# A GRU with a projection on one core: r and z sums of steps 0 and 1 begun in PSUM, from biases and x's product by halves of the weights

### Which function is being tuned?

```python
# x: (B=32, T=32, D=256); h starts as cond_2048 (32, 256)
def cell(h, x_t):
    gi = x_t @ W_ih + b_ih            # 256 -> 3*256
    gh = h @ W_hh + b_hh
    r = sigmoid(i_r + h_r)
    z = sigmoid(i_z + h_z)
    n = tanh(i_n + r * h_n)
    return (1 - z) * n + z * h        # the new h, kept for every t
scale = mean(abs(weight))
w = clip(round(weight / (scale + 1e-10)), -1, 1) * scale
out = x + hs @ w.T + bias
```

### What was edited?

For steps 0 and 1 the r and z sums start in PSUM without a trip over VectorE and ScalarE. TensorE writes both biases straight into step 0's sums of r and z (and b_hh into that of n); VectorE copies them out as `gate_bias`, from which ScalarE writes step 1's sums. x's product of steps 0 and 1 is added to these by halves of W_ih: the first halves of both steps, then the second halves (`direct_product`). Only x's part of n, 64 columns instead of 192, still goes by another bank and VectorE. Two of six early clearing matmuls are gone, one of them after x's product of step 0. The loads change too: h0 goes ahead of the biases, W_hh's z part is split between the queues, x comes in two halves, and w_out, the second x and the output bias no longer wait for W_ih's first half. Last, an alignment puts the first TensorE instruction at slot 96 of a block of 256 slots.

```diff
-WARM = 1
-BIAS_BANK = 1, 1
+DIRECT = 2
+FETCH, FIRST_SLOT = 256, 96
...
-            load_x(0, 0)
+            def load_first_x(part, signal):
+                steps = slice(part * GROUP // 2, (part + 1) * GROUP // 2)
+                sp.dma_start(x_in[:, steps, :, :].rearrange("p t c b -> p (t c b)"),
+                             xT[:, part * GROUP // 2 * BW:(part + 1) * GROUP // 2 * BW]).then_inc(signal, 16)
+            load_first_x(0, s_x[0])
             sp.dma_start(wi[:, 0].rearrange("p j n -> p (j n)"), w_ih[:, 0, :]).then_inc(s_wi[0], 16)
             sp.dma_start(wh[:, 0].rearrange("p j n -> p (j n)"), w_hh[:, 0, :]).then_inc(s_wh[0], 16)
-            sp.wait_ge(s_wi[0], 16)
+            sp.dma_start(wh_z[:, 0].rearrange("p j n -> p (j n)"), w_hz[:, 0, :]).then_inc(s_wz[0], 16)
+            load_first_x(1, s_xb)
             sp.dma_start(wt[:, :, :], w_out).then_inc(s_wo, 16)
             load_x(1, 1)
             sp.dma_start(out_bias[:, :], b_out.to_broadcast([P, D])).then_inc(s_obias, 16)
...
+            act.dma_start(h_init[:, :], h0).then_inc(s_h0, 16)
             act.dma_start(bias_row[:, :], gate_biases.rearrange("j a n -> a (j n)")).then_inc(s_bias, 16)
-            act.dma_start(h_init[:, :], h0).then_inc(s_h0, 16)
             act.dma_start(wi[:, 1].rearrange("p j n -> p (j n)"), w_ih[:, 1, :]).then_inc(s_wi[1], 16)
             act.dma_start(wh[:, 1].rearrange("p j n -> p (j n)"), w_hh[:, 1, :]).then_inc(s_wh[1], 16)
-            act.dma_start(wh_z[:, :].rearrange("p c j n -> p c (j n)"), w_hz).then_inc(s_wz, 16)
+            act.dma_start(wh_z[:, 1].rearrange("p j n -> p (j n)"), w_hz[:, 1, :]).then_inc(s_wz[1], 16)
             act.wait_ge(s_const, 1)
...
-                if not peeled(t, T - 1):
+                if not (known_below(t, DIRECT - 1) or peeled(t, T - 1)):
                     act.wait_ge(s_inputs, t + 2)
-                    if not known_below(t, 1):
-                        act.wait_ge(s_u, t)
+                    act.wait_ge(s_u, t)
                     seed(s + 1)
...
-            act.wait_ge(s_flags, 6)
-            act.wait_ge(s_inputs, 1)
-            seed(0)
+            act.wait_ge(s_flags, 4)
+            act.wait_ge(s_gbias, 2)
+            act.activation(ps_sums[1], gate_bias[:, 1:, :], ACT.Copy).then_inc(s_seed, 1)
             for t in range(RING):
...
-                if s % GROUP == 0:
+                if peeled(t, GROUP // 2):
+                    pe.wait_ge(s_xb, 16)
+                elif s % GROUP == 0:
                     pe.wait_ge(s_x[s // GROUP % 2], 16 * (rounds + 1))
-                if not known_below(t, 2):
+                if peeled(t, 2):
+                    pe.wait_ge(s_inputs, 1)
+                else:
                     pe.wait_ge(s_inputs, t)
                 for c in range(HALVES):
-                    if known_below(t, 1):
-                        pe.wait_ge(s_wi[c], 16)
                     done = tiles(input_bank(t), x_in[:, s % RING, c, :], wi[:, c], 0, GATES * BW,
                                  start=c == 0, stop=c == 1, seeded=False)
                 done.then_inc(s_gi, 1)
+            def direct_product(t, parts):
+                for c in parts:
+                    if t == 0:
+                        pe.wait_ge(s_wi[c], 16)
+                    x = x_in[:, t, c, :]
+                    tiles(ps_r[t], x, wi[:, c], BW, 2 * BW)
+                    tiles(ps_z[t], x, wi[:, c], 2 * BW, 3 * BW)
+                    done = tiles(input_bank(t)[:, 0:BW], x, wi[:, c], 0, BW, start=t > 0 and c == 0, stop=c == 1)
+                    if c == HALVES - 1:
+                        done.then_inc(s_gi, 1)
             def hidden_product(t, s):
                 old = hT_init[:, :, :] if known_below(t, 1) else hT[:, :, (s - 1) % RING, :]
...
                     pe.wait_ge(s_hT, HALVES * t + c + 1)
                     if known_below(t, 1):
                         pe.wait_ge(s_wh[c], 16)
-                    if c == 0:
-                        pe.wait_ge(s_seed, t + 1)
+                    if c == 0 and not known_below(t, 1):
+                        pe.wait_ge(s_seed, t)
                     done = tiles(ps_r[s % 2], old[:, c], wh[:, c], BW, 2 * BW)
                 done.then_inc(s_rp, 1)
                 for c in range(HALVES):
                     done = tiles(ps_n[s % 2], old[:, c], wh[:, c], 0, BW)
                 done.then_inc(s_rn, 1)
-                if known_below(t, 1):
-                    pe.wait_ge(s_wz, 16)
                 for c in range(HALVES):
+                    if known_below(t, 1):
+                        pe.wait_ge(s_wz[c], 16)
                     done = tiles(ps_z[s % 2], old[:, c], wh_z[:, c], 0, BW)
                 done.then_inc(s_zp, 1)
...
-            def spread_biases():
+            def spread(bank, first, start=False):
                 for j in range(BLOCKS):
-                    done = pe.matmul(ps_biases[j * B:(j + 1) * B, :], ones[0:1, 0:B],
-                                     bias_row[0:1, j * BIASES:(j + 1) * BIASES], start=True, stop=True,
-                                     tile_position=(0, j * B), skip_group_check=True)
-                done.then_inc(s_biasp, 1)
+                    at = j * BIASES + first * BW
+                    done = pe.matmul(bank[j * B:(j + 1) * B, :], ones[0:1, 0:B], bias_row[0:1, at:at + BW],
+                                     start=start, stop=True, tile_position=(0, j * B), skip_group_check=True)
+                return done
             def keep_warm():
                 pe.matmul(ps_y, zeros[:, 0:P], zeros[:, :], start=True, stop=True, skip_group_check=True)
+            pe.addr_align(FETCH, offset=FIRST_SLOT, max_nops=0)
             pe.wait_ge(s_const, 1)
-            for i, gates in enumerate(ps_gates):
-                for k in range(GATES):
-                    if (i, k) != BIAS_BANK:
-                        set_flags(gates[:, k, :])
+            set_flags(ps_gates[0][:, GATES - 1, :])
+            set_flags(ps_gates[1][:, GATES - 1, :])
+            set_flags(ps_r[1])
+            set_flags(ps_z[1])
             pe.wait_ge(s_const, 2)
             pe.wait_ge(s_bias, 16)
-            spread_biases()
-            for _ in range(WARM):
-                keep_warm()
-            input_product(0, 0, 0)
-            pe.wait_ge(s_spread, 1)
-            set_flags(ps_gates[BIAS_BANK[0]][:, BIAS_BANK[1], :])
-            input_product(1, 1, 0)
+            for side in (0, GATES):
+                spread(ps_r[0], side + 1, start=side == 0)
+                spread(ps_z[0], side + 2, start=side == 0)
+            spread(ps_n[0], GATES).then_inc(s_biasp, 1)
+            spread(ps_in[:, 0:BW], 0, start=True).then_inc(s_biasp, 1)
+            keep_warm()
+            pe.wait_ge(s_gbias, 2)
+            pe.wait_ge(s_x[0], 16)
+            direct_product(0, (0,))
+            pe.wait_ge(s_seed, 1)
+            direct_product(1, (0,))
+            direct_product(0, (1,))
+            direct_product(1, (1,))
             for t in range(FLAG_STEP + 1):
...
                 dve.wait_ge(s_gi, t + 1)
-                if not known_below(t, 2):
-                    dve.wait_ge(s_seed, t - 1)
+                if peeled(t, 0):
+                    dve.tensor_copy(inputs[:, s % 2, 0, :, 1], input_bank(t)[:, 0:BW]).then_inc(s_inputs, 1)
+                    return
+                if peeled(t, 1):
+                    dve.tensor_tensor(inputs[:, s % 2, 0, :, 1], input_bank(t)[:, 0:BW], gate_bias[:, 0, :],
+                                      ALU.add).then_inc(s_inputs, 1)
+                    return
+                if not peeled(t, 2):
+                    dve.wait_ge(s_seed, t - 2)
                 dve.tensor_tensor(inputs[:, s % 2, 0:GATES, :, 1], input_bank(t).rearrange("p (g e) -> p g e", g=GATES),
-                                  gate_bias[:, :, :], ALU.add).then_inc(s_inputs, 1)
+                                  gate_bias[:, 0:GATES, :], ALU.add).then_inc(s_inputs, 1)
...
+                if known_below(t, DIRECT):
+                    dve.wait_ge(s_inputs, t + 1)
                 dve.wait_ge(s_rn, 2 * (t + 1))
...
-            dve.tensor_copy(biases[:, :, :, :].rearrange("p i g e -> p (i g e)"), ps_biases).then_inc(s_spread, 1)
-            dve.wait_ge(s_spread, 1)
-            dve.tensor_tensor(gate_bias[:, 1:3, :], biases[:, 0, 1:3, :], biases[:, 1, 1:3, :], ALU.add).then_inc(s_gbias, 1)
-            dve.tensor_copy(gate_bias[:, 0, :], biases[:, 0, 0, :]).then_inc(s_gbias, 1)
+            dve.tensor_copy(gate_bias[:, 1:, :], ps_sums[0]).then_inc(s_gbias, 1)
+            dve.wait_ge(s_biasp, 2)
+            dve.tensor_copy(gate_bias[:, 0, :], ps_in[:, 0:BW]).then_inc(s_gbias, 1)
+            dve.wait_ge(s_gbias, 1)
             for i in range(2):
-                dve.tensor_copy(inputs[:, i, GATES, :, 1], biases[:, 1, 0, :]).then_inc(s_gbias, 1)
-            dve.wait_ge(s_gbias, 4)
+                dve.tensor_copy(inputs[:, i, GATES, :, 1], gate_bias[:, GATES, :]).then_inc(s_gbias, 1)
```

(10 more changed lines are left out.)

### What does the profiler show before the change?

How to read it: one execution, slowest core, us unless ns; L and a number is a source line. 1 busy time by engine, 2 the same in 40 slices (tenths; PEclk the granted TensorE clock), 3 DMA queues, 4 the chain that set the end, 5 groups by cost and what they waited for, 6 DMA issues and landing times.

```text
span 81.6 us, 5188 instructions
## 1 busy us (share of the span) xinstructions
PE 67.6 (83%) x2130; PEld 44.9 (55%) x2130; DVE 61.2 (75%) x319; ACT 38.0 (47%) x172; POOL 0.2 (0%) x4
## 2 busy tenths in 40 slices
PE   4999978978997799679977997799878997797640
PEld 4722656656565466456555664566556655565510
DVE  2043187999997789888898889788988797779760
ACT  0420175555456445644465556555564446444600
POOL 0000000000000000000000000000000000000000
PEclk9999999999999999999999999999999999999999
DMA  0899300400025000500051005000422001100202
GB/s 23 205 384 402 97 8 0 137 0 12 0 77 155 5 8 11 183 8 0 0 160 37 0 0 164 29 0 0 124 74 59 0 13 66 57 0 8 68 2 63
DMA packets 4986, 5.38 MB, mean 66 GB/s; under 512 B 1037, under 2 KB 4205, under 8 KB 4974
## 3 DMA queue, kind: packets, MB, share of 16 engines
q1 hardware_dynamic: 4396, 4.26, 17.2%
q10 hardware_dynamic: 578, 0.96, 3.2%
HBM read 4.17 MB, written 1.05 MB: 64 GB/s over the span
## 4 chain that ended last, share of the span: by engine, by line
PE 45%; DVE 35%; DMA 7%; ACT 5%; issue 3%; ACTq 1%
PE ps_gates L284 23%; DVE n_pre L435 11%; PE ps_in L284 11%; PE ps_y L321 9%; DVE states L449 9%; DMA wi<-w_ih 7%; DVE addends L442 6%; ACT inputs L243 5%; DVE hT L452 4%; PE ps_y L284 2%; DVE inputs L417 2%; DVE wt L482 1%; DVE w_delta L479 1%; DVE w_ternary L474 1%; PE ps_gates L334 1%
## 5 line engine op out<-in xcount | busy, mean ns | idle before, releaser
L284 PE MATMUL ps_gates<-wh,hT 128*32 128x64 f32 x992 | 21.3, 224 | 9.6 <-DVE hT L452 9.2
L284 PEld LDWEIGHTS ps_gates<-wh,hT 128*32 128x32 f32 x992 | 16.1, 109 | 20.5 <-DVE hT L452 17.8
L284 PE MATMUL ps_in<-wi,x_in 128*32 128x192 f32 x496 | 26.7, 332 | 0.1
L435 DVE TENSOR_TENSOR_SCAN n_pre<-ps_gates,inputs 128x64 f32<-128x64 f32 x64 | 15.1, 277 | 9.5 <-ACT inputs L243 8.3
L243 ACT ACTIVATE inputs<-ps_gates 128x64 f32<-128x64 f32 x32 | 7.4, 233 | 24.8 <-PE ps_gates L284 24.8
L284 PEld LDWEIGHTS ps_in<-wi,x_in 128*32 128x32 f32 x496 | 13.7, 111 | 3.4 <-DMA wi<-w_ih 0.8
L449 DVE TENSOR_TENSOR_SCAN states<-factors,addends 128x64 f32<-128x64 f32 x64 | 15.2, 279 | 0.0
L248 ACT ACTIVATE addends<-n_pre 128x32 f32<-128x32 f32 x64 | 13.3, 233 | 0.6 <-DVE n_pre L435 0.4
L236 ACT ACTIVATE ps_gates<-inputs 128x192 f32<-128x192 f32 x32 | 10.8, 337 | 4.2 <-PE ps_gates L334 4.2
L284 PE MATMUL ps_gates<-wh_z,hT 128*32 128x64 f32 x496 | 12.6, 219 | 0.0
L417 DVE TENSOR_TENSOR inputs<-ps_in,gate_bias 128x192 f32<-128x192 f32 x31 | 10.6, 341 | 1.4 <-PE ps_in L284 1.4
(11 more groups left out here) (45 smaller groups left out, 21.0 us busy)
## 6 DMA issues: line engine op xcount, KB each, us to landing
x_in<-xT SPq DMA_DIRECT2D x8, 128.0 KB, 2.5
x_res<-x_rows SPq DMA_DIRECT2D x8, 128.0 KB, 2.3
y_rows<-y SPq DMA_DIRECT2D x7, 128.0 KB
wi<-w_ih SPq DMA_DIRECT2D x1, 384.0 KB, 3.8
wi<-w_ih ACTq DMA_DIRECT2D x1, 384.0 KB, 5.4
wh<-w_hh SPq DMA_DIRECT2D x1, 256.0 KB, 5.2
wh<-w_hh ACTq DMA_DIRECT2D x1, 256.0 KB, 5.4
wh_z<-w_hz ACTq DMA_DIRECT2D x1, 256.0 KB, 5.6
```

The lines of the kernel that those rows point to most:

```text
L284: done = pe.matmul(bank[j * B:(j + 1) * B, :], stationary, w[:, j, c0:c1], start=start, stop=stop, tile_position=(0, j * B), skip_group_ch ...
L435: dve.tensor_tensor_scan(n_pre[:, half, :].rearrange("p e k -> p (e k)"), ps_gates[s % 2][:, GATES - 1, c * BW:(c + 1) * BW], inputs[:, s ...
```

### How fast was the old version?

| what | us |
|---|---|
| time, median of 3 runs (lowest to highest) | 84.14 (83.44 to 84.20) |
| time of the profiled execution | 83.53 |
| span of the profiled execution | 81.6 |
| TensorE matmuls busy | 67.6 (83%) |
| TensorE weight loads busy | 44.9 (55%) |
| VectorE busy | 61.2 (75%) |
| ScalarE busy | 38.0 (47%) |

### What happened to the run time?

The kernel now needs 3.5% more time.

The changed kernel takes 86.84 us (median of 4 runs, 86.71 to 87.09) against 84.08 us of the kernel before beside it: a ratio of 1.0348, 95% interval 1.029 to 1.0406, slower by 2.8 us.

The account below looks back on a forecast made before the run. The prediction took the chain to wait for W_ih's second half, then run on TensorE alone to step 0's r sum, with later steps hanging on it. 84.14 - 1.9 + 0.3 = 82.5 us, range 81.5 to 83.6 us.

Parts of the forecast that it names:

- what the new prologue brings: Ahead of step 0, from the landing of W_ih's second half: about 1.4 us of TensorE work instead of 3.3.
- 1.9 less 0.3: Ahead of step 0: 1.9 us gained, 0.3 us taken off for bias spreading, VectorE copies and possibly later W_hh.
- the 1.0 to 1.2 us allowed: Second halves of both steps' x products: 48 records, 0.8 us at later steps' pace, 0.2 to 0.4 us more here.
- what is won ahead of step 0 comes off the end: Steps after 0: each hangs on step 0's h, so what is taken from the 3.3 us shortens the total.
- the strongest way to slower: TensorE's instruction fetches at other places: 28 steps lose 0.1 us each, giving 85.3 us; slower by over 1%: 0.06.

### Why was the prediction wrong?

**Right: what the new prologue brings.** It was forecast that behind the landing of W_ih's second half only small products would be left, and that step 0's r would come some 1.6 us earlier (1.9 less 0.3). Measured: its sigmoid starts at 8.96 instead of 10.53 us, 1.57 us earlier. The 48 records of the second halves took 1.28 us (7.19 to 8.47), a little more than the 1.0 to 1.2 us allowed. That the size fits is in part luck. W_ih's second half, issued at 1.73 us, landed 4.7 us later, at 6.43, ahead of the 7.14 us of before, in spite of the loads put beside it: 0.71 us that weren't forecast. From its landing to step 0's sigmoid it took 2.53 us instead of 3.39, so that the work behind the landing gave 0.86 us and not 1.6. TensorE still had first halves to do until 0.76 us after the landing, where the prediction had them end just after it. W_hh's second half was no later than before: 5.2 us from issue to landing, before 5.4.

**Wrong: that what is won ahead of step 0 comes off the end.** The prediction took the steps behind it as they were. But TensorE's program arrives in blocks (packets of 16 KB in the trace, with stops 255 to 257 records apart), and the change put 201 more records ahead of step 0's product of h (315 instead of 114) and moved the program's start. TensorE then stood still six times between 10.37 and 35.28 us with its operands ready, until a block had come. Steps 1 to 11 so lost 4.8 us against the same steps before, which turns a lead of 1.57 us into a lag of 3.2 us at step 31 of the profiled executions; the times differ by 2.8 us. That is the main cause of the measured outcome. That the program's supply makes the stops is shown by the transfers, as every stop ends 2.4 to 2.8 us after the last 16 KB transfer began, and by runs that kept all the work and moved only the program: with the alignment taken out the kernel took 84.76 us, a ratio to before of 1.014 instead of 1.035, and with the first instruction at slot 119 instead of 96 it took 85.48 us (ratio 1.022), with every stop up to 40 us gone but the first, which grew to 1.89 us. Without the alignment the steps still lost 2.7 us of the 4.8, so that the place at slot 96 is not all of it.

**Named and undervalued: the strongest way to slower.** The prediction had named the instruction fetches at other places, as 0.1 us in each of 28 steps and 85.3 us, and put 0.06 on slower. The kind was right, the form not: a few stops of 0.3 to 0.9 us in the chain of work that ended last, in the first pass over the code, none once the loop's code was there. The trace of before had the means to see it: one 16 KB transfer for about every two steps (4.0 to 4.7 us), and the end of the block ahead passed by TensorE only 2.9 to 3.3 us after its start (by the count of records from its gap at 27.86 us, an estimate). The changed kernel's stops show that 2.4 to 2.8 us of this are needed, which leaves a spare of under 1 us.

**Why the first stop comes.** In the changed kernel TensorE passes the end of the first block, by the count of records, at 6.12 us, while the weights still come, and the next block's transfer starts at 8.87 us, as the loads run out (the windows of the trace show 267 GB/s from 8 to 9 us and none from 9 to 10). Before, the end was passed at 10.57 us by the same count, after the loads, and the transfer started 0.95 us later. With w_out, the second x and the output bias held back until W_hh had landed, the transfer started at 7.28 us, the first stop went from the chain, and the kernel took 85.49 us (ratio 1.026, 1.017 to 1.035, which doesn't stand clear of the changed kernel's 1.035). So the loads had held the transfer back; the prediction had looked at what they do to the weights alone.

**What a block's end costs.** Up to 0.91 us of the chain in the changed kernel; in the kernel before, at the ends that the count gives, no stop in the chain, and a gap of 0.10 us in the weight loads at one of them.

**What stays open.** Why the later blocks stay late. With the first stop gone they still came late. With five idle VectorE copies in steps 1 to 3 the kernel took 87.31 us: the pauses held the steps up by 0.87 us and the stops shrank by 0.7, so that pausing gained nothing. The kernel before, put at the same places of its blocks, had no stops at all (it took 85.50 us, for a late landing of W_ih), so the places alone don't make them either. In the kernel before, the next transfer started 1.0 to 1.4 us after a block's end; in the changed one it started 2.2 to 2.6 us after it behind most of the stops, which with the 2.4 us to use is more than the 4.2 us of two steps. The traces show where the transfers start: in all eight kernels each of the 47 of 16 KB between 10 and 40 us starts close to a point where TensorE's program waits for another engine, 40 of them in the last eight weight-load records of a step's work or in the pause behind it, the other 7 in the last six of the product of h or right behind it. So a block's end that lies far ahead of such a point may get its next block late. That the wait sets the start wasn't tested. No variant kept the whole lead: the best, with those loads held back and the first instruction at slot 119, took 84.26 us, 1.1% over before.

### What carries over to other kernels?

Instructions are a load too: here one 16 KB transfer of 0.9 to 1.6 us for every 256 records of TensorE or so, in code that ran for the first time. Before more or smaller instructions are put ahead of a loop or in straight code, count the records between two block ends, and see in the trace by how much each instruction transfer came ahead of its use; a spare of under 1 us, as in the kernel before, was gone with 201 records more ahead of step 0. Read the share of "issue" in the chain of the engine with the most instructions, and compare the steps one by one: a lead at step 0 says nothing of the end until the later steps are seen to keep their pace.

### What did the runs show of the hardware?

An instruction transfer of 16 KB took 0.9 to 1.6 us in the first 40 us of these two kernels, and where TensorE stood waiting for its block, it went on 2.4 to 2.8 us after the start of the transfer (2.3 to 2.8 us over all the variants). The second block's transfer waited behind the bulk loads: its start came 2.75 us after the block's end (as counted) in the changed kernel, where the DMA engines moved 390 GB/s from 7 to 8 us and 267 from 8 to 9, and 1.16 us after it in the same kernel with w_out, the second x and the output bias held back, where they moved 77 GB/s from 7 to 8 us. In the second and third rounds of TensorE's loop its code wasn't fetched again: from 38 to 70 us the kernel before and the changed one show no 16 KB packet. The changed kernel without the alignment shows one, at 52.58 us. The kernel before with its program moved to slot 40 had one transfer more at the start, from 1.86 to 4.05 us, during which two DMA issues on two queues took 2.58 and 2.56 us instead of about 0.43. And behind a standstill of TensorE's weight loads of 2.01 us (1.89 us in the chain), with the first instruction of the changed kernel at slot 119, the granted clock fell to 0.50 of full speed from 12.6 to 16.0 us; behind one of 2.34 us, in the changed kernel with five idle VectorE copies, it was 1.00 through to 20 us, so the length of the standstill alone doesn't tell.
